# Seven products of quarters in place of eight in the down projection of a cross-attention and feed-forward block

## The edit

The down product is written as a 2 x 2 product of quarters (256 x 256) and made with seven products of quarters, M1 to M7, in place of eight (Strassen's scheme, in the form with shared sums). Before the first use GpSimd makes four sums of quarters of the weight (`weight_sum`), and for each sequence four of the hidden activations (`hidden_sum`); ScalarE rounds each to a high part and GpSimd subtracts for the low part. ScalarE now writes the relu in 32 bits (`hidden`) and copies the high part from it; the scaling of the down weights moves to ScalarE. Behind the products VectorE adds M5 (twice), M2, M3 and M4 to quarters of `base` and builds the running sums `usum` 1 and 2 (ScalarE: `usum` 0), and GpSimd adds these to the quarters, four additions for a sequence. Stores are by quarters. The rounding to 16-bit high parts of the next xT stands elsewhere in ScalarE's order, and GpSimd's low part of it and the powers stand behind or among the new sums. The first mix tile waits for the halves of the xT split one by one. The core of the diff:

```diff
+        wdown_hi = sb("wdown_hi", [P, 7, 2, D // 2], PART)
+        wdown_lo = sb("wdown_lo", [P, 7, 2, D // 2], PART)
+        wsum = [ctx_sb[i // 2][:, i % 2, :].rearrange("p (j d) -> p j d", j=2) for i in (0, 1, 2, 3)]
+        hidden = wexp[:, :, 0:L]
+        tsum = [wup[:, i, :].rearrange("p (j l) -> p j l", j=2) for i in range(4)]
+        usum = [wdown[:, i, :] for i in range(3)]
+        tsum_parts = [t[:].rearrange("p h (j l) -> p h j l", j=2) for t in (ctx_hi[0], ctx_lo[0], ctx_hi[1], ctx_lo[1])]
...
+        first, second = slice(0, D // 2), slice(D // 2, D)
+        A11, A12, A22, S1, S2, S3, S4 = range(7)
+        c11, c12 = (slice(0, 2), first), (slice(2, 4), first)
+        c21, c22 = (slice(0, 2), second), (slice(2, 4), second)
+        M1, M5, M6, M2, M7, M3, M4 = range(7)
+        NM = 7
+        NV = 5
+        NU = 4
+        def down_tile(b, n, t):
+            if b == B - 1 and n == M4 and t == 1:
+                return high(3)[:, first]
+            return high(n % 4)[:, (first, second)[t]]
...
+            def store(b):
+                store_pool(b, c11, out_stored[0], 2)
+                store_vector(b, c12, out_stored[1], 4)
+                if b == B - 1:
+                    store_pool(b, c22, out_stored[3], 4)
+                    for t in (0, 1):
+                        store_vector(b, (slice(t, t + 1), second), out_stored[2], 5 + t)
+                else:
+                    store_vector(b, c21, out_stored[2], 5)
+                    store_pool(b, c22, out_stored[3], 4)
...
-                        pe.wait_ge(out_ready, (b - 2) * LT + m + 1)
+                        pe.wait_ge(usum_ready[2], b - 1)
+                        pe.wait_ge(part_added, (b - 1) * NV)
...
             def mix(b, tiles):
                 pe.wait_ge(attnT_in, b * KT * 16)
-                pe.wait_ge(xT_split, b * 2 + 2)
                 for t in tiles:
                     pe.wait_ge(base_ready, (b - 1) * LT + expert_read(t))
+                    if t == 0:
+                        rows = slice(0, P)
+                        for k in range(KT):
+                            pe.wait_ge(xT_split, b * 2 + 1 + k // 2)
+                            pe.matmul(low(0)[:], xT_hi[:, k, rows], attnT[:, k, :], start=(k == 0), stop=False)
+                            pe.matmul(low(0)[:], xT_hi[:, k, rows], attnT[:, KT + k, :], start=False, stop=False)
+                            mm = pe.matmul(low(0)[:], xT_lo[:, k, rows], attnT[:, k, :], start=False, stop=(k == KT - 1))
+                        mm.then_inc(mix_ready, 1)
+                        continue
                     mix_product(t, slice(0, D)).then_inc(mix_ready, 1)
...
                     else:
-                        pe.wait_ge(out_ready, (b - 1) * LT + f + 1)
+                        pe.wait_ge(usum_ready[2], b)
+                        pe.wait_ge(part_added, b * NV)
                     rows = slice(f * P, f * P + P)
                     product(high(f)[:], lambda k: wup_hi[:, k, rows], lambda k: wup_lo[:, k, rows],
                             lambda k: yT[:, k, :], lambda k: yT[:, KT + k, :], KT).then_inc(up_ready, 1)
...
+            def down_product(b, n, w, hi, lo):
+                for t in (0, 1):
+                    at = down_tile(b, n, t)
+                    for j in (0, 1):
+                        pe.matmul(at, hi(j, t), wdown_hi[:, w, j, :], start=(j == 0), stop=False)
+                        pe.matmul(at, hi(j, t), wdown_lo[:, w, j, :], start=False, stop=False)
+                        mm = pe.matmul(at, lo(j, t), wdown_hi[:, w, j, :], start=False, stop=(j == 1))
+                    if t == 1 or (b == B - 1 and n == M4):
                         mm.then_inc(down_ready, 1)
-                        continue
...
+            def down(b, products):
+                for n in products:
+                    if n == M1:
+                        if b == 0:
+                            pe.wait_ge(wdown_split, 1)
+                        pe.wait_ge(hT_split, b * KT + 2)
+                        down_product(b, n, A11, *hidden_quarter(0, first))
+                    elif n == M5:
+                        if b == 0:
+                            pe.wait_ge(wdown_split, 2)
+                        pe.wait_ge(tsum_split, b * 4 + 1)
+                        down_product(b, n, S1, *hidden_sum(0))
+                    elif n == M6:
+                        pe.wait_ge(hT_split, b * KT + 3)
+                        pe.wait_ge(tsum_split, b * 4 + 2)
+                        down_product(b, n, S2, *hidden_sum(1))
+                    elif n == M2:
+                        pe.wait_ge(hT_split, b * KT + KT)
+                        down_product(b, n, A12, *hidden_quarter(2, first))
+                    elif n == M7:
+                        if b == 0:
+                            pe.wait_ge(wdown_split, 4)
+                        pe.wait_ge(tsum_split, b * 4 + 3)
+                        pe.wait_ge(usum_ready[0], b + 1)
+                        down_product(b, n, S3, *hidden_sum(2))
+                    elif n == M3:
+                        pe.wait_ge(part_added, b * NV + 2)
+                        down_product(b, n, S4, *hidden_quarter(2, second))
+                    else:
+                        pe.wait_ge(tsum_split, b * 4 + 4)
+                        pe.wait_ge(usum_ready[1], b + 1)
+                        if b == B - 1:
...
                 expert(b, (3,))
                 if b == 1:
-                    down(b, (0, 1, 2, 3))
+                    down(b, range(NM))
                 else:
-                    down(b, (0, 1))
+                    down(b, range(0, 4))
             mix(3, (0, 1, 2, 3))
-            down(2, (2, 3))
+            down(2, range(4, NM))
             expert(3, (0, 1, 2))
             gate_last(3)
             up(3, range(KT))
             expert(3, (3,))
-            down(3, (0, 1, 2, 3))
+            down(3, range(NM))
         @block.scalar
...
+            def hidden_high(b, f):
+                n = b * KT + f + 1
+                act.wait_ge(up_ready, n)
                 if b >= 1:
-                    act.wait_ge(down_ready, b * LT)
-                nc.scalar.activation(hT_hi[:, f, :], high(f)[:], ACT.Relu).then_inc(hT_hi_ready, 1)
+                    act.wait_ge(tsum_ready, b * 4)
+                    act.wait_ge(down_ready, b * NM)
+                elif f == 0:
+                    act.wait_ge(wexp_split, KT)
+                nc.scalar.activation(hidden[:, f, :], high(f)[:], ACT.Relu).then_inc(hidden_ready, 1)
+                act.wait_ge(hidden_ready, n)
+                cols = first if f < 2 else slice(0, L)
+                nc.scalar.copy(hT_hi[:, f, cols], hidden[:, f, cols]).then_inc(hT_hi_ready, 1)
+            def tsum_high(b, i):
+                act.wait_ge(tsum_ready, b * 4 + i + 1)
+                if b >= 1:
+                    act.wait_ge(down_ready, b * NM)
+                else:
+                    act.wait_ge(proj_ready, 6)
+                nc.scalar.copy(tsum_parts[i][:, 0, :, :], tsum[i]).then_inc(tsum_hi_ready, 1)
+            def first_usum(b):
+                act.wait_ge(down_ready, b * NM + 1)
+                if b >= 1:
+                    act.wait_ge(usum_added, b * NU)
+                else:
+                    act.wait_ge(wdown_split, 4)
...
             qk_high(3)
             norm(0, 2)
+            act.wait_ge(wdown_in, 16)
+            for half in halves:
+                nc.scalar.mul(wdown[:, half, :], wdown[:, half, :], W_SCALE).then_inc(wdown_scaled, 1)
...
+                        wdown_high_sums(0)
                     for m in range(KT):
                         attn_high(b + 1, m)
+                    if b == 0:
+                        wdown_high_sums(2)
+                    else:
+                        xT_high(b + 1, halves[0])
                 else:
...
-                relu_high(b, 0)
+                if 1 <= b < B - 1:
+                    xT_high(b + 1, halves[1])
+                hidden_high(b, 0)
                 shift_x2(b, 0)
                 shift_x2(b, 1)
-                relu_high(b, 1)
+                hidden_high(b, 1)
+                if b >= 1:
+                    tsum_high(b, 0)
                 shift_x2(b, 2)
                 shift_x2(b, 3)
-                relu_high(b, 2)
+                hidden_high(b, 2)
                 if b == 0:
-                    relu_high(b, 3)
-                if b + 1 < B:
-                    xT_high(b + 1)
-                if b >= 1:
-                    relu_high(b, 3)
+                    tsum_high(b, 0)
+                hidden_high(b, 3)
+                tsum_high(b, 1)
+                tsum_high(b, 2)
+                first_usum(b)
+                if b == 0:
+                    xT_high(1, halves[0])
+                    xT_high(1, halves[1])
+                tsum_high(b, 3)
...
+                    for q in (0, 2) if t < 2 else (1, 3):
+                        dve.wait_ge(out_stored[q], b * 16)
```

(195 more changed lines are left out.)

42 lines of the change are left out of this document (22 added, 20 removed).

## The program it belongs to

```python
# x: (4, 512, 512), ctx: (4, 512, 256)
q = ctx @ Wq.T + bq
k = ctx @ Wk.T + bk                      # 128 wide
a = softmax(q @ k.T)                     # (4, 512, 512)
x = x + layernorm(x) @ a.T               # einsum 'bln,bmn->blm'
y = layernorm(x)
logits = y @ W_gate.T                    # 8 experts
rw = softmax(top_k(logits, 2))
shared = relu(y @ W_up.T) @ W_down.T     # both 512 x 512
return x + shared + sum(rw) * (y @ W_expert)
```

## Baseline

| | |
|---|---|
| time, median of 3 | 200.27 us |
| profiled execution: its time, its span | 201.3 us, 199.5 us |
| TensorE (PE) busy | 195.4 us, 98% of the span |
| weight loads (PEld) busy | 109.1 us, 97 to 98 ns each |
| VectorE (DVE) busy | 131.3 us, 66% |
| ScalarE (ACT) busy | 88.7 us, 44% |
| GpSimd (POOL) busy | 62.6 us, 31% |
| chain that ended last | PE 82%, DVE 8%, DMA 3%, ACT 3%, POOL 1% |
| low half of xT on GpSimd (L1026) | 8 operations of 128x1024, 2130 ns each |
| granted TensorE clock in the three down stretches looked at | 1.00 |

### Profiler output for the unedited kernel

How to read it: one execution, slowest core, us unless ns; L and a number is a source line. 1 busy time by engine, 2 the same in 40 slices (tenths; PEclk the granted TensorE clock), 3 DMA queues, 4 the chain that set the end, 5 groups by cost and what they waited for, 6 DMA issues and landing times.

```text
span 199.5 us, 3193 instructions
## 1 busy us (share of the span) xinstructions
PE 195.4 (98%) x1195; PEld 109.1 (55%) x1195; DVE 131.3 (66%) x316; ACT 88.7 (44%) x147; POOL 62.6 (31%) x65
## 2 busy tenths in 40 slices
PE   7999999999999999999999999999999999999995
PEld 2449675874444445864444445864444447844444
DVE  2578989898994368869852459779845692145323
ACT  4489966669910043767600053757600541054000
POOL 1299988571791031200540032100640230000000
DMA  5897995395508305599253205689011187000023
GB/s 188 320 418 308 201 402 105 68 241 126 110 0 291 133 0 105 101 244 130 56 177 138 108 0 105 120 228 183 2 48 57 26 84 181 29 3 0 0 105 105
DMA packets 36735, 26.17 MB, mean 131 GB/s; under 512 B 32240, under 2 KB 32624, under 8 KB 35440
## 3 DMA queue, kind: packets, MB, share of 16 engines
q1 hardware_dynamic: 36720, 25.98, 48.6%
HBM read 13.91 MB, written 4.19 MB: 91 GB/s over the span
## 4 chain that ended last, share of the span: by engine, by line
PE 82%; DVE 8%; DMA 3%; ACT 3%; POOL 1%; issue 1%; SPq 1%; ACTq 0%
PE big L286 21%; PE big L288 21%; PE big L287 21%; PE big L442 2%; PE big L438 2%; PE big L439 2%; DMA ctx_sb<-in_ctxT 2%; PE big L342 2%; PE big L500 2%; PE big L498 2%; PE big L499 2%; DVE y_hl L847 2%; DVE wup_lo L853 1%; DMA wqkb<-in_WqkbT 1%; PE big L292 1%; DVE row_max L771 1%
## 5 line engine op out<-in xcount | busy, mean ns | idle before, releaser
L644 ACT ACTIVATE x<-x,neg_mean 128x512 f32<-128x512 f32 x16 | 11.5, 720 | 59.3 <-DVE neg_mean L842 59.3
L1038 POOL TENSOR_TENSOR rstd<-var,minus_half 128x1 f32<-128x1 f32 x16 | 12.6, 790 | 53.8 <-DVE neg_mean L842 53.8
L1026 POOL TENSOR_TENSOR xT_lo<-xT_sb,xT_hi 128x1024 f16<-128x1024 f32 x8 | 16.9, 2130 | 33.0 <-ACT xT_hi L592 33.0
L288 PE MATMUL big<-attnT,xT_lo 128*128 128x512 f16 (+2 forms) x84 | 26.0, 321 | 0.0
L287 PE MATMUL big<-attnT,xT_hi 128*128 128x512 f16 (+2 forms) x84 | 26.0, 321 | 0.0
L286 PE MATMUL big<-attnT,xT_hi 128*128 128x512 f16 (+2 forms) x84 | 25.9, 321 | 0.0
L903 DVE SCALAR_TENSOR_TENSOR base<-big,base 128x512 f32<-128x512 f32 (+2 forms) x18 | 11.4, 631 | 21.4 <-PE big L288 17.0
L287 PE MATMUL big<-yT,wup_hi 128*128 128x512 f16 x60 | 22.7, 379 | 0.0
L288 PE MATMUL big<-yT,wup_lo 128*128 128x512 f16 x60 | 22.7, 379 | 0.0
L286 PE MATMUL big<-yT,wup_hi 128*128 128x512 f16 x60 | 22.7, 379 | 0.0
L287 PE MATMUL big<-wdown_lo,hT_hi 128*128 128x512 f16 (+2 forms) x56 | 19.2, 349 | 0.0
(11 more groups left out here) (144 smaller groups left out, 395.5 us busy)
## 6 DMA issues: line engine op xcount, KB each, us to landing
x_sb<-in_x SPq DMA_DIRECT2D x4, 1024.0 KB, 5.7
out<-base SPq DMA_DIRECT2D x15, 256.0 KB, 2.5
xT_sb<-in_xT SPq DMA_DIRECT2D x3, 1024.0 KB, 5.9
ctx_sb<-in_ctxT SPq DMA_DIRECT2D x4, 512.0 KB, 5.5
wexp<-in_Wexpg SPq DMA_DIRECT2D x1, 1040.0 KB, 12.9
xT_sb<-in_xT SPq DMA_DIRECT2D x2, 512.0 KB, 8.4
wup<-in_WupT SPq DMA_DIRECT2D x1, 1024.0 KB, 14.4
wdown<-in_WdownT SPq DMA_DIRECT2D x1, 1024.0 KB, 9.5
```

Of the source, the lines that this page charges most:

```text
L288: mm = pe.matmul(bank_out, lhs_lo(k), rhs_hi(k), start=False, stop=(k == n - 1))
L644: nc.scalar.activation(x2[:, t, :], x2[:, t, :], ACT.Identity, bias=neg_mean2[:, b, t:t + 1]).then_inc(x2_centred, 1)
L1026: nc.gpsimd.tensor_tensor(xT_lo[:, half, :], xT_sb[:, half, :], xT_hi[:, half, :], ALU.subtract).then_inc(xT_split, 1)
L1038: nc.gpsimd.tensor_tensor(rstd2[:, b, t:t + 1], var2[:, b, t:t + 1], minus_half[:, 0:1], ALU.pow).then_inc(rstd2_ready, 1)
```

## A guess before measuring

TensorE, busy 98% of the span, was taken as the bound; 3.9 us saved less 2.4 lost (0.8 + 0.5 + 0.4 + 0.7) gave 1.5 to 1.7 us faster: 198.7 us, 8 in 10 between 196.8 and 201.0.

## Timing with the edit

Change in run time: +7.5%.

The changed kernel takes 215.81 us, the median of 4 runs (213.99 to 216.21), against 200.26 us of the kernel before beside it (200.21 to 200.81). The ratio is 1.0745, with a 95% interval of 1.0717 to 1.0773: 15.5 us slower. The profiled execution took 216.21 us, with a span of 214.3 us, 14.8 us more than the 199.5 of before.

What follows compares the result with a forecast made beforehand.

Steps and rivals of the forecast that it cites:

- TensorE saves 1.3 us a sequence: Down projection: 84 matmuls of 256 columns (9.1 us) replace 48 of 512; 1.3 us less per sequence, 5.2 in all.
- What it adds lies on engines with room: Added work fits on the other engines, though GpSimd is one queue; 512 elements take it 1.16 us per operation.
- The sums end ahead of the products in sequences 1 and 2: In sequences 1 and 2, GpSimd's sums and low parts finish before the product that reads them.
- The queue between sequences 0 and 1 costs 0.8 us, late sums 0.5: GpSimd's queue delays sequence 1's first residual to about 72 us, its expert product 0.8; late sums in sequence 0 cost 0.5.
- A weight sum ahead of a power costs 0.4 us: On GpSimd, a weight sum standing ahead of the last power2 costs 0.4 us.
- The last sequence loses 0.7 us: Final additions and stores end the kernel near 16.2 us after the last up product, against 15.5: 0.7 us lost.
- At worst 201.2 us: 32-bit GpSimd sums take 1.54 us, queue 3 us later in sequence 0, 1.5 at end; over 0.3% slower: chance 0.16.

## Afterwards

### Why the prediction was wrong

The prediction was 198.7 us, faster by 1.6; measured were 215.81, slower by 15.5. The main cause is the length of GpSimd's added operations, which double that engine's busy time, from 62.6 to 124.1 us. They cost in two ways: what queues behind them on GpSimd comes late, and VectorE is held up in operations that run beside them. With all of them cut to 8 columns and everything else in place the kernel took 197.34 us, 18.5 us less than the changed one and 3.0 less than the one before. Cutting the low halves of the down weights alone gave back 6.0 us, and VectorE's busy time fell by 5.5 us, from 142.8 to 137.3. Cutting the additions behind the products alone gave back 7.7 us, and VectorE's busy time fell by 1.0 us, so that part is mainly the queue. The 4.8 us that are left of the 18.5, if the parts add up, stand against the sums of weights and hidden activations and the latter's low halves, which were not cut by themselves.

- **TensorE saves 1.3 us a sequence.** Nearly right: 84 matmuls of 256 columns took 9.17 us where 48 of 512 took 10.36, so 1.19 us a sequence.
- **"What it adds lies on engines with room."** This is the step that failed most. GpSimd was 31% busy, but the time when it is busy is not free to VectorE. In sequence 0 its low halves of the down weights (about 2.1 us each) overlap four VectorE operations of 0.75 us that read two tensors in SBUF; those took 6.58 us together, up to 2.61 each. The gate (the choice of experts) was found 5.8 us later, and TensorE waited 3.88 us for the expert's first result. With the low halves cut to 8 columns the four took 2.74 us, and with the uncut halves started only after the gate they took 2.74 us as well: it is the overlap that stretches them, not the amount of work. The amount costs too, in the queue: with the halves started after the gate the kernel took 213.56 us, only 2.3 less, since the second and third of the seven products then waited 3.63 and 2.03 us for their operands; VectorE got its time back, with 137.5 us busy. ScalarE's casts of the weights stood in both runs, so they are not the cause. The Trainium skill, page "SBUF — State Buffer", section "Who interferes with whom", says that a VectorE instruction with two SBUF inputs contends with a GpSimd instruction that reads SBUF; of VectorE's two-port modes, which `tensor_scalar` can enter, it says that whoever issues first gets the shared ports for the whole instruction. The trace agrees with both: a subtraction of two tensors of 8 elements took 1.81 us and not 0.17 and ended within 0.02 us of GpSimd's operation, and so did a scaling of 4 elements with one tensor input, which took 1.90 us and not 0.17. The trace of the kernel before shows it already: VectorE's operation for the variance, of 4 elements a partition, took 1.36 to 1.62 us in three of the four sequences, and each time ended 0.02 us behind GpSimd's low half of xT.
- **The sums end ahead of the products in sequences 1 and 2.** Wrong: the third of the seven products waited 2.27 and 1.15 us there. The prediction gave no working for this step. The sums wait for the hidden tiles, and ScalarE took the first of them 3.8 us late in sequence 1, because the split of the next xT (x transposed) into high and low half had been moved ahead, with a gate subtraction that took 1.81 us beside GpSimd's low half of it. With that split put back behind the hidden sums both waits were gone, but the next mix and the expert products that need the transposed y waited longer, and the kernel took 217.94 us. Late tiles alone make no wait either: with all new GpSimd operations cut to 8 columns the first tile was still taken 3.0 us late, and no product waited for its sum. Of the two places tried for the split in GpSimd's queue, neither is free.
- **No price on the granted clock.** Not in the sum at all. Behind TensorE's wait of 2.27 us in sequence 1 the clock was 0.52 of full speed for 3.5 us. With eight matmuls of zeros in that wait it stayed at 1.00, the down projection of that sequence fell from 13.28 to 11.53 us and the kernel from 215.81 to 214.01. The Trainium skill, page "TensorE: Matmul & The Clock Gate", section "What's actually happening", calls the lower rate the default that activity lifts; the filled wait agrees. In sequence 0 the slower expert tile (4.27 us and not 2.59) cost little by itself, since the third product had to wait for its sum anyway: in the run with the additions cut short the same tile took 5.07 us, and the third product had no wait.
- **The queue between sequences 0 and 1 costs 0.8 us, late sums 0.5.** The mechanism was right, the size was not. The four additions took 1.24 us each (1.16 assumed) and stood ahead of the power; the first residual came at 79.85 us, and sequence 1 from its mix to its expert products took 3.39 us longer, 2.5 of it in two waits for the transposed y. With the additions cut short it took 0.49 us longer. The late sums in sequence 0 were 1.16 us.
- **A weight sum ahead of a power costs 0.4 us.** About right: in the up products of sequence 0 TensorE waited 0.22 and 0.27 us for low halves of the up weights, and with all new GpSimd operations cut to 8 columns both waits were gone.
- **The last sequence loses 0.7 us.** It lost 1.68 us: the chain of four additions and the stores issued behind them was right in kind and 1 us short.
- **At worst 201.2 us.** This bound counted longer sums only, neither the loss on VectorE nor the clock.

What stays open: how the last 4.8 us divide among the sums, and whether the parts add up: no run joins only two of these cuts.

### What to carry to other kernels

An engine at 31% is not an engine with room: before work is moved to GpSimd, list what VectorE runs in the same stretch with two inputs in SBUF, and its small `tensor_scalar` operations that something waits for, and add GpSimd's operation to each of those. The trace before a change can show the price: look for small VectorE operations that end together with one of GpSimd. A saving of TensorE that is paid in a chain over other engines is worth only what the chain's slack leaves: here 4.8 us of matmuls stood against 62 us of new GpSimd work in one queue. Cutting every new operation to a few columns, with all waits kept, tells in one run whether such a scheme can pay at all: here 197.34 us, so the seven products can pay by at most 3.0 us if the sums cost next to nothing, and the sums are what has to be made cheaper.

### What the runs showed of the hardware

- A subtraction of 8 elements on VectorE took 1.81 us, a scaling of 4 elements (one tensor input) 1.90 us and an operation on two tensors of 512 elements up to 2.61 us while GpSimd read SBUF; alone they take 0.17, 0.17 and 0.75. GpSimd pays as well: 2.56 to 2.61 us where 2.13 is the time alone.
- After 2.27 us without a matmul TensorE ran on at full speed for 0.8 us and then at the lower level for about 3.5 us (granted clock 0.52); after waits of 1.15 to 1.76 us the clock stayed at 1.00. After 3.9 us the next tile took 4.27 us in one execution and 5.07 us in another, for 2.59 at full speed.
- A GpSimd addition or subtraction of 512 elements took 1.24 to 1.31 us from two 32-bit tensors into 32 bits, and 1.16 into 16 bits; where VectorE ran beside it, two additions took 1.7 us each.
